# Two-layer gated cross-attention decoder with a routed last stage: set-up work on ScalarE, layer 1's keys on VectorE, weight splits in layer 0, six tiles in the chain's banks

## The chip, the core and the metric

The kernel runs on one core of a Trainium2 chip. A core has TensorE (PE: matmuls and transposes, with PEld for its weight loads), VectorE (DVE), ScalarE (ACT), GpSimd (POOL) and SyncE (SP, which here issues DMAs), each with an instruction queue of its own that runs in order, and which meet through semaphores. The metric is the device time of one execution in microseconds (us), lower is better; the time before is the median of three runs, and the profile is that of one execution.

## What is computed

Two batches of T = 512 tokens with D = 128 features pass through two layers. Each layer adds a gated cross-attention to a 154-row context and then a gated second part:

```python
x = x + tanh(g_xattn[0]) * xattn0(layernorm(x), ctx)      # 16 heads of 8, then relu MLP 128 -> 256 -> 128
x = x + tanh(g_ffn[0])   * ffn0(layernorm(x))             # int weights / 127; silu(gate) * up, hidden 384
x = x + tanh(g_xattn[1]) * xattn1(layernorm(x), ctx)      # 16 heads, scores clipped to +-10000, then Wo
x = x + tanh(g_ffn[1])   * moe(layernorm(x))              # 8 experts of 344, top 2 per token

def moe(x):
    topk_w, topk_idx = top_k(x @ Ws + bs, 2);  w = softmax(topk_w)
    combine = sum(one_hot(topk_idx, 8) * w[..., None], axis=1)
    h = silu(einsum('td,edf->tef', x, Wg)) * einsum('td,edf->tef', x, Wu)
    return einsum('ted,te->td', einsum('tef,efd->ted', h, Wd), combine)
```

All eight experts are computed for all tokens, and the weights of the chosen two make the sum.

## The kernel before

**Units.** The 16 heads lie in four groups j of four heads. A unit is one layer, batch and group: u = l*8 + b*4 + j, so units 0 to 7 are layer 0 (batch 0, then 1) and 8 to 15 layer 1. Each unit goes through a chain of steps:

- `stack.l.j` writes the keys of group j into `k_st`, one copy per head, each masked to its head's rows by `head_mask` (four instructions, L408; both batches at once). Layer 0's four are VectorE's, layer 1's four GpSimd's.
- `scan.u.k` (k = 0 to 7): TensorE makes scores, VectorE takes the row maxima (L788). Two PSUM banks (0 and 1) take turns.
- `shift.u`: VectorE splits the maxima in two parts (`mx_parts`, L801 and L802), TensorE transposes them (L975), ScalarE copies them into the query rows (`q_st`, L585), so that the next matmuls give scores less their maximum.
- `exps.u.t` (t = 0 to 4): TensorE makes transposed scores in banks 2 and 3, ScalarE exponentiates them (L592). In layer 1 `clamp.u.t` (VectorE, L808) bounds them.
- `values.u` multiplies with the values (bank 4; ScalarE copies out, L598), `share.u` turns the result back and divides by the sum of weights (L814, L817).

**Between units.** `norm`/`normed` are the layernorms by half batches (VectorE L753, L756, L765; the reciprocal root on GpSimd, L497 and L498), `turn` transposes them (TensorE L943, a copy on ScalarE), `query` projects them (ScalarE's `qk_hi` L579, VectorE's remainder `qk_lo` L774, then three DMAs of SP into `q_st`); `join` collects a batch's heads, then `mlp_up`, `mlp_down`, `ffn_up`, `ffn_down` in layer 0 and `out_proj` in layer 1. `bias` adds an output bias into x on GpSimd (L511). `scale_q`, `ctx_r`, `v_ones` and `values_in` are set-up: scaled query weights, a repeated context, and the value matrices copied out of PSUM (L722, L728). All are on VectorE.

**Experts.** The experts' up and gate weights (padded to 352 hidden rows each: 22 tiles of 128 rows, 44 with both batches) come by `load.0` and `load.1`, and `load.2` brings the down weights. `split.n` (n = 0 to 7) takes a 128x704 piece apart into a rounded high part (ScalarE, `w_hi`, L651) and the rest (GpSimd, `w_lo`, L528). A tile is `up.n` (six 128x512 matmuls: high by high, low by high, high by low, for gate and for up; ScalarE's tanh L665; VectorE's two products L882 and L895 into `e_h`), `weigh.n` (GpSimd multiplies with the routing weights, one or two instructions, L543) and `down.n` (four matmuls into the batch's sum, eight instructions in the trace). `route` and `comb` make the routing weights: logits, the top two, a transpose, and 16 DMAs that spread them over partitions.

**Banks.** Banks 6 and 7, `G_BANK`, are the banks through which the whole chain of norm, query, MLP and projections runs, by turns. The first `EARLY` = 10 up tiles use them as well: their gate takes one and their up the other. Later tiles use banks 0 to 3, which the scans and exps have left by then, two tiles at a time.

```python
if n < EARLY:
    wait_g_full(act, g_turn[step])
    gate_in_psum = g_bank(g_turn[step])
else:
    act.wait_ge(eg_full, n - EARLY + 1)
    gate_in_psum = ps[:, A_BANK[n % 2], :]
```

**What sets the order.** The table `ORDER` lists the steps of each engine (`tensor`, `vector`, `scalar`, `gpsimd`), and every engine runs its own list top to bottom. SP follows the tensor list: it issues the DMAs of `keys`, `query`, `load` and `comb` in that order, and a wait of one holds those behind it. Layer 0's last part and layer 1's expert stage are tied to memory too: `w_raw0` and `w_lo0` lie where layer 0's queries and keys lie, so that `load.0` waits for the last read of those; `w_raw1` lies where the integer weights `f_int` of layer 0's FFN lie, so that it waits for `ffn_w` (L742) having read them. Every matmul is issued by the helper `mm`, line 912, so TensorE's rows are told apart by tile names.

```python
if w == 0:
    sp.wait_ge(e_full, 5 * L0_UNITS)
    sp.wait_ge(f_ready, 1)
to = e_down[:] if w == 2 else w_raw[w][:]
sp.dma_start(to, a["experts"][:, w, :]).then_inc(ld_experts[w], 16)
```

Of the kernel before, what the change touches and what calls it, by code (L numbers as in the profile page):

```python
# [49 lines left out]
def units():  # L50
# [6 lines left out]
        scale_q keys.0 norm.0.0.0 normed.0.0.0 norm.0.0.1 norm.0.1.0 turn.0.0.0 normed.0.0.1 query.0.0.0  # L57
        turn.0.0.1 query.0.0.1 turn.0.1.0 norm.0.1.1 normed.0.1.0 stack.0.0 query.0.1.0 normed.0.1.1 v_ones
        ctx_r turn.0.1.1 stack.0.1 stack.0.2 scan.0.0 scan.0.1 scan.0.2 scan.0.3 scan.0.4 scan.0.5 query.0.1.1
        scan.0.6 scan.0.7 keys.1 scan.1.0 scan.1.1 shift.0 scan.1.2 stack.0.3 scan.1.3 scan.1.4 exps.0.0  # L60
        scan.1.5 values_in.0 exps.0.1 exps.0.2 scan.1.6 scan.1.7 exps.0.3 scan.2.0 exps.0.4 scan.2.1 rests.0
# [5 lines left out]
        scan.5.1 stack.1.2 shift.4 scan.5.2 values.3 exps.4.0 scan.5.3 ffn_w exps.4.1 scan.5.4 scan.5.5 exps.4.2
        stack.1.3 scan.5.6 share.3 scan.5.7 exps.4.3 scan.6.0 exps.4.4 rests.4 join.0.0.0 scan.6.1 values.4
        shift.5 mlp_up.0.0 scan.6.2 join.0.0.1 exps.5.0 exps.5.1 scan.6.3 scan.6.4 mlp_down.0.0 mlp_up.0.1
        exps.5.2 scan.6.5 share.4 normed.1.0.0 norm.1.0.0 normed.1.0.1 exps.5.3 scan.6.6 mlp_down.0.1 scan.6.7  # L70
# [1139 lines left out]
```

## Time and profile before

| | us |
|---|---|
| median of three runs | 294.14 (294.06 to 294.14) |
| the profiled execution | 294.03 |
| its span | 292.0 |
| TensorE busy | 253.7 (87%), 1372 instructions |
| VectorE busy | 213.6 (73%), 561 |
| GpSimd busy | 126.7 (43%), 123 |
| ScalarE busy | 117.9 (40%), 229 |
| PE share of the chain that ended last | 68% (VectorE 22%) |

The span is the time from the first to the last instruction of the profile, and 2.03 us lie around it. The stages follow each other in it: set-up and the first scans up to about 34 us, layer 0 up to about 105 us (its second batch's FFN overlaps with layer 1's first units), layer 1's attention up to about 180 us, and the experts' tiles up to the end. Each stage has its own limit, so the shares of the whole say little; the rows further down are read by stage.

### The profile page before, as it was taken

How to read it: one execution, taken by the hardware profiler on the slowest of the kernel's cores; microseconds unless marked ns; L12 is line 12 of the kernel's file. 1: busy time of each engine (PE TensorE's matmuls, PEld its weight loads, DVE VectorE, ACT ScalarE, POOL GpSimd, SP SyncE). 2: the span in 40 equal slices, each digit the busy share in tenths (PEclk: the TensorE clock that was granted, in tenths of full speed). 3: DMA queues.
4: the chain of work that ended last, by engine and by line, in shares of the span. 5: the costliest groups of instructions: out<-in, count | busy, mean ns of one | idle time of the engine just before them, and what ended most of it. 6: DMA issues, size and time to landing. Idle time of an engine off the chain costs nothing.

```text
span 292.0 us, 4202 instructions
## 1 busy us (share of the span) xinstructions
PE 253.7 (87%) x1372; PEld 183.8 (63%) x1372; DVE 213.6 (73%) x561; ACT 117.9 (40%) x229; POOL 126.7 (43%) x123
## 2 busy tenths in 40 slices
PE   1458799999997889889697898879999999999995
PEld 0236354568753767545454454668888888989884
DVE  2898977768872799898899877786477566473572
ACT  2212355575546354667465562320323233121230
POOL 5710049902020110142911045661568877483880
PEclk9999899999999999999899999995999999999999
DMA  5352720000006940041000040100111121111000
GB/s 143 67 109 72 219 33 0 0 3 1 0 2 128 395 177 2 1 89 22 1 0 0 18 131 0 36 9 29 36 40 37 44 66 36 38 51 58 2 0 36
DMA packets 10568, 15.57 MB, mean 53 GB/s; under 512 B 2210, under 2 KB 7716, under 8 KB 10164
## 3 DMA queue, kind: packets, MB, share of 16 engines
q1 hardware_dynamic: 9600, 14.92, 18.3%
q10 hardware_dynamic: 948, 0.40, 0.5%
q8 instruction: 11, 0.18, 0.3%
q14 instruction: 9, 0.07, 0.1%
HBM read 10.63 MB, written 0.56 MB: 38 GB/s over the span
## 4 chain that ended last, share of the span: by engine, by line
PE 68%; DVE 22%; issue 4%; ACT 3%; DMA 1%; POOL 1%; ACTq 1%; DVEq 0%; POOLq 0%
PE ps L912 62%; DVE mx L788 5%; DVE ex L808 3%; DVE xn L765 3%; PE ps L1018 2%; DVE k_st L408 2%; PE ps L975 2%; DMA bq<-in_bq 1%; DVE mx_parts L801 1%; DVE stats L753 1%; DVE qk_lo L774 1%; DVE mx_parts L802 1%; PE ps L943 1%; DVE o_tok L882 1%; PE ps L1028 1%
## 5 line engine op out<-in xcount | busy, mean ns | idle before, releaser
L543 POOL TENSOR_TENSOR e_h<-e_h,q_st 128x512 f32<-128x512 f32 (+3 forms) x55 | 71.0, 1290 | 50.5 <-DVE e_h L895 46.2
L788 DVE TENSOR_REDUCE mx<-ps 128x2 f32<-128x308 f32 x128 | 56.6, 472 | 13.5 <-PE ps L912 11.5
L912 PE MATMUL ps<-k_st,q_st 128*128 128x308 f32 x128 | 48.5, 413 | 5.9 <-DVE mx L788 5.6
L592 ACT ACTIVATE ex<-ps 128x512 f32<-128x512 f32 x80 | 45.2, 601 | 14.6 <-PE ps L912 13.7
L912 PEld LDWEIGHTS ps<-e_down,e_h 128*128 128x128 f32 x352 | 43.6, 197 | 1.7
L912 PE MATMUL ps<-e_down,e_h 128*128 128x128 f32 x352 | 43.7, 280 | 0.0
L912 PEld LDWEIGHTS ps<-k_st,q_st 128*128 128x128 f32 x128 | 25.6, 205 | 21.8 <-DVE mx L788 13.2
L912 PE MATMUL ps<-qk_hi,w_hi 128*128 128x512 f32 x88 | 37.5, 426 | 1.9 <-DVE o_tok L882 1.5
L912 PE MATMUL ps<-qk_lo,w_hi 128*128 128x512 f32 x88 | 35.3, 401 | 0.0
L912 PE MATMUL ps<-qk_hi,w_lo 128*128 128x512 f32 x88 | 35.2, 400 | 0.0
L912 PE MATMUL ps<-q_st,k_st 128*128 128x512 f32 x80 | 33.8, 449 | 1.0 <-ACT ex L592 0.5
L497 POOL TENSOR_SCALAR rstd<-mv 128x2 f32<-128x2 f32 x16 | 3.6, 225 | 68.5 <-DVE mv L756 68.5
L882 DVE SCALAR_TENSOR_TENSOR o_tok<-o_tok,ps 128x512 f32<-128x512 f32 x22 | 15.1, 687 | 20.4 <-ACT o_tok L665 20.4
L665 ACT ACTIVATE o_tok<-ps 128x512 f32<-128x512 f32 x22 | 13.2, 599 | 39.2 <-PE ps L912 39.2
L665 ACT ACTIVATE xn<-ps 128x512 f32<-128x512 f32 x22 | 13.2, 598 | 30.4 <-PE ps L912 30.4
L882 DVE SCALAR_TENSOR_TENSOR xn<-xn,ps 128x512 f32<-128x512 f32 x22 | 15.1, 687 | 10.9 <-ACT xn L665 10.8
L912 PEld LDWEIGHTS ps<-qk_hi,w_hi 128*128 128x128 f32 x88 | 16.8, 191 | 7.5 <-issue 4.0
L912 PEld LDWEIGHTS ps<-q_st,k_st 128*128 128x128 f32 x80 | 15.0, 195 | 9.5 <-ACT q_st L585 4.2
L912 PEld LDWEIGHTS ps<-qk_hi,w_lo 128*128 128x128 f32 x88 | 16.8, 191 | 4.1
L528 POOL TENSOR_TENSOR w_lo<-w_raw,w_hi 128x704 fp32r<-128x704 f32 x8 | 13.5, 1692 | 13.5 <-ACT w_hi L651 13.5
L912 PEld LDWEIGHTS ps<-qk_lo,w_hi 128*128 128x128 f32 x88 | 16.9, 192 | 3.1 <-issue 0.2
L808 DVE TENSOR_SCALAR ex<-ex 128x1024 f32<-128x1024 f32 (+1 forms) x24 | 16.2, 697 | 1.7 <-ACT ex L592 1.7
(108 smaller groups left out, 384.3 us busy)
## 6 DMA issues: line engine op xcount, KB each, us to landing
q_st<-comb_rows SPq DMA_DIRECT2D x16, 256.0 KB, 3.2
w_raw<-in_experts SPq DMA_DIRECT2D x2, 1408.0 KB, 7.5
...
e_down<-in_experts SPq DMA_DIRECT2D x1, 1408.0 KB, 11.8
...
```

The source lines that it names most:

```text
L408: last = engine.tensor_tensor(k_st[l][:, j, b, to:to + G * width].rearrange("p (g c) -> p g c", g=G), keys.unsqueeze(1).broadcast_to([128, ...
L528: nc.gpsimd.tensor_tensor(w_lo[w][:, cols], w_raw[w][:, cols], w_hi[w][:, cols].bitcast(F32), ALU.subtract).then_inc(split_lo, 1)
L543: ins = nc.gpsimd.tensor_tensor(h, h, comb_row[first:end, m % ROW_SLOTS, :], ALU.mult)
L592: nc.scalar.activation(ex[:, u % 2, t, :], ps[:, E_BANK[n % 2], :], ACT.Exp).then_inc(e_read, 1)
L665: nc.scalar.activation(e_sg[n % 2], gate_in_psum, ACT.Tanh, scale=0.5).then_inc(e_tanh, 1)
L765: nc.vector.tensor_scalar(xn[:, b, q, :], x[:, b * QT + q, :], mv[:, b, q, 0:1], rstd[:, b, q:q + 1], ALU.subtract, ALU.mult).then_inc(xn_ ...
L788: nc.vector.tensor_reduce(mx[:, u % 2, k // 2, 2 * (k % 2):2 * (k % 2) + 2], ps[:, A_BANK[n % 2], 0:2 * S].rearrange("p (h s) -> p h s", h=2),
L808: nc.vector.tensor_scalar(w, w, float(np.exp(-FLOOR)), 1.0, ALU.max, ALU.min).then_inc(clamped, 1)
L882: nc.vector.scalar_tensor_tensor(e_sg[n % 2], e_sg[n % 2], 1.0, gate_in_psum, ALU.add, ALU.mult)\
L912: return nc.tensor.matmul(o, lhsT, rhs, start=start, stop=stop, skip_group_check=True)
L975: last = nc.tensor.transpose(tr[0:2 * G, q * 128:(q + 1) * 128], mx_parts[:, u % 2, q, :, :].rearrange("p a g -> p (a g)"), ident[:])
L1018: last = nc.tensor.transpose(tr[:, q * 128:(q + 1) * 128], pv[:, u % 2, q * 128:(q + 1) * 128], ident[:])
```

## The change

1. **ScalarE takes set-up.** `scale_q`, `ctx_r`, `values_in` and `stack.0.1` to `stack.0.3` go from VectorE to ScalarE. A stack step is eight ACTIVATEs there (a copy scaled by a column of `head_mask`: four of 128x2x154 and four of 128x2x32, both batches at once); `values_in` is five copies in place of nine.
2. **VectorE takes layer 1's keys.** `stack.1.0` to `stack.1.3` go from GpSimd to VectorE, in the same four-instruction form. GpSimd keeps the fill of `q_st`'s last rows for layer 1, which follows them.
3. **The weights are split during layer 0.** `w_raw0` and `w_lo0` get a place of their own and `e_down` takes the shared one. So `load.0` waits for nothing, `load.1` for `ffn_w`, `load.2` for layer 0's last exps; all splits but two run in layer 0 on GpSimd, all eight on ScalarE.
4. **`EARLY` is 6**, so tiles 6 to 9 use banks 0 to 3.
5. **The table** of all four engines is written anew.

The core of the diff:

```diff
-EARLY = 10
+EARLY = 6
...
     "scalar": """
...
-        query.1.1.1 split.0 shift.10 split.1 exps.10.0 values.9 exps.10.1 exps.10.2 exps.10.3 exps.10.4 shift.11
...
+        exps.5.4 shift.6 ffn_up.0.0.1 turn.1.0.1 split.0 ffn_up.0.1.0 values.5 ffn_up.0.0.2 exps.6.0 split.1
+        ffn_up.0.1.1 exps.6.1 ffn_up.0.1.2 exps.6.2 exps.6.3 split.2 exps.6.4 split.3 split.4 turn.2.0.0 split.5
...
-        w_raw0, w_lo0 = weight_parts(0)
+        e_down = sb("e_down", [128, ET * 128])
...
+        w_raw, w_lo = zip(*[weight_parts(w) for w in range(2)])
...
                 if step[0] == "load":
                     w = step[1]
-                    if w == 0:
+                    if w == 1:
+
+                        sp.wait_ge(f_ready, 1)
+                    if w == 2:
 
                         sp.wait_ge(e_full, 5 * L0_UNITS)
-                        sp.wait_ge(f_ready, 1)
...
+                    if l:
+
+                        sp.wait_ge(zeroed, 3)
                     for r, src in enumerate((qk_hi, qk_lo, qk_hi)):
...
-                    if j == J - 1:
-                        for l in range(2):
-                            pool.wait_ge(k_ready[l], J)
-                        nc.gpsimd.memset(q_st[1][96:128, :, :, :].bitcast(U32), 0).then_inc(zeroed, 1)
-                        pool.wait_ge(zeroed, 3)
+                if step == ("stack", 1, J - 1):
+
+                    pool.wait_ge(*before)
+                    pool.wait_ge(k_first, 1)
+                    pool.wait_ge(k_ready[0], J - 1)
+                    pool.wait_ge(k_ready[1], J)
+                    nc.gpsimd.memset(q_st[1][96:128, :, :, :].bitcast(U32), 0).then_inc(zeroed, 1)
...
+                elif kind == "scale_q":
+                    act.wait_ge(ld_q, 32)
+                    nc.scalar.mul(wq[:], wq[:], SCALE)
+                    nc.scalar.mul(bq[:], bq[:], SCALE).then_inc(q_scaled, 1)
...
+                elif step in STACKED_BY_ACT:
+                    _, l, j = step
+                    wait_keys(act, l)
+                    keys = k_rows[l][:, j, :].rearrange("p (b c) -> p b c", b=B)
+                    for first, to, width in STACK:
+                        for g in range(G):
+                            last = nc.scalar.activation(
+                                k_st[l][:, j, :, to + g * width:to + (g + 1) * width],
+                                keys[:, :, first:first + width], ACT.Identity, scale=head_mask[:, g:g + 1])
+                    last.then_inc(k_ready[l], 1)
```

**VectorE ahead of the first scan.** `xn` is a normed token tile, `k_st` the stacked keys, `mx` the scan's maxima. Before (two steps, `stack.0.0` and `stack.0.1`, stand ahead of the first L788):

```order
L774 SCALAR_TENSOR_TENSOR qk_lo<-ps,bq,qk_hi 128x256
L765 TENSOR_SCALAR xn<-x,mv,rstd 128x128 x2
L408 TENSOR_TENSOR k_st<-q_st,head_mask 128x616
L408 TENSOR_TENSOR k_st<-q_st,head_mask 128x128
L408 TENSOR_TENSOR k_st<-q_st,head_mask 128x616
L408 TENSOR_TENSOR k_st<-q_st,head_mask 128x128
L765 TENSOR_SCALAR xn<-x,mv,rstd 128x128 x2
L408 TENSOR_TENSOR k_st<-q_st,head_mask 128x616
L408 TENSOR_TENSOR k_st<-q_st,head_mask 128x128
L408 TENSOR_TENSOR k_st<-q_st,head_mask 128x616
L408 TENSOR_TENSOR k_st<-q_st,head_mask 128x128
L788 TENSOR_REDUCE mx<-ps 128x2 x2
```

In the changed kernel only `stack.0.0` stands there:

```order
L791 SCALAR_TENSOR_TENSOR qk_lo<-ps,bq,qk_hi 128x256
L770 BN_STATS stats<-x 128x6 x2
L773 BN_AGGR mv<-stats 128x2 x2
L782 TENSOR_SCALAR xn<-x,mv,rstd 128x128 x2
L734 TENSOR_TENSOR k_st<-q_st,head_mask 128x616
L734 TENSOR_TENSOR k_st<-q_st,head_mask 128x128
L734 TENSOR_TENSOR k_st<-q_st,head_mask 128x616
L734 TENSOR_TENSOR k_st<-q_st,head_mask 128x128
L782 TENSOR_SCALAR xn<-x,mv,rstd 128x128 x2
L805 TENSOR_REDUCE mx<-ps 128x2 x2
```

The second stack of the list before (`stack.0.1`) is ScalarE's now, and so are the two behind it.

**GpSimd's splits.** `w_lo` is the low part of the expert weights, `rstd` the layernorms' reciprocal root, `e_h` a weighed tile. Before, they follow all norms of layer 0 and layer 1's first norm:

```order
L498 TENSOR_TENSOR rstd<-rstd,mhalf 128x2
L528 TENSOR_TENSOR w_lo<-w_raw,w_hi 128x704 x4
L511 TENSOR_TENSOR x<-x,bias_out 128x512 x2
L528 TENSOR_TENSOR w_lo<-w_raw,w_hi 128x704 x2
L497 TENSOR_SCALAR rstd<-mv 128x2
L498 TENSOR_TENSOR rstd<-rstd,mhalf 128x2
L497 TENSOR_SCALAR rstd<-mv 128x2
L498 TENSOR_TENSOR rstd<-rstd,mhalf 128x2
L543 TENSOR_TENSOR e_h<-e_h,q_st 128x512
L528 TENSOR_TENSOR w_lo<-w_raw,w_hi 128x704
```

In the changed kernel the first six lie between the norms of layer 0's end and layer 1's start (the two `rstd` pairs in the middle are `norm.2.0.0` and `norm.2.0.1`, which layer 1's first queries need):

```order
L532 TENSOR_TENSOR w_lo<-w_raw,w_hi 128x704
L525 MEMSET q_st 32x4096
L499 TENSOR_SCALAR rstd<-mv 128x2
L500 TENSOR_TENSOR rstd<-rstd,mhalf 128x2
L499 TENSOR_SCALAR rstd<-mv 128x2
L500 TENSOR_TENSOR rstd<-rstd,mhalf 128x2
L532 TENSOR_TENSOR w_lo<-w_raw,w_hi 128x704 x5
L516 TENSOR_TENSOR x<-x,bias_out 128x512
L499 TENSOR_SCALAR rstd<-mv 128x2
```

Four norms (batch 1's) that stood ahead of these splits stand behind them now, and the fill of `q_st`'s last rows stands behind `split.0`.

**TensorE between the last projection and the routing of batch 1.** `wo`/`o_t` is `out_proj`, `qk_hi`/`w_hi` an up tile, `e_down`/`e_h` a down tile, `ident`/`xn` the transposes `turn.3.1.0` and `turn.3.1.1`, `ws` the routing's logits. Before:

```order
L912 MATMUL ps<-wo,o_t 128x128 x2
L912 MATMUL ps<-qk_hi,w_hi 128x512
L912 MATMUL ps<-qk_lo,w_hi 128x512
L912 MATMUL ps<-qk_hi,w_lo 128x512
L912 MATMUL ps<-qk_hi,w_hi 128x512
L912 MATMUL ps<-qk_lo,w_hi 128x512
L912 MATMUL ps<-qk_hi,w_lo 128x512
L943 MATMUL ps<-ident,xn 128x128 x2
L912 MATMUL ps<-e_down,e_h 128x128 x8
L943 MATMUL ps<-ident,xn 128x128 x2
L912 MATMUL ps<-e_down,e_h 128x128 x4
L912 MATMUL ps<-ws,xt 128x8 x4
```

In the changed kernel two down tiles stand between that projection and an up tile (`up.8`, the six rows), and another two down tiles between the turns:

```order
L929 MATMUL ps<-wo,o_t 128x128 x2
L929 MATMUL ps<-e_down,e_h 128x128 x8
L929 MATMUL ps<-qk_hi,w_hi 128x512
L929 MATMUL ps<-qk_lo,w_hi 128x512
L929 MATMUL ps<-qk_hi,w_lo 128x512
L929 MATMUL ps<-qk_hi,w_hi 128x512
L929 MATMUL ps<-qk_lo,w_hi 128x512
L929 MATMUL ps<-qk_hi,w_lo 128x512
L960 MATMUL ps<-ident,xn 128x128 x2
L929 MATMUL ps<-e_down,e_h 128x128 x8
L960 MATMUL ps<-ident,xn 128x128 x2
L929 MATMUL ps<-e_down,e_h 128x128 x4
```

What moved is that `turn.3.1.0` has two more down tiles ahead of it (with `up.7`, which stood there before, now ahead of the projection), and that all steps behind it are the same.

## Rows read from the trace of the kernel before

**Rows 1.** Stretch, length, busy of PE, PEld, DVE, ACT, POOL, granted clock, DMA.

```profile
60.00:90.00 30.00, 29.43 (x178) 21.04 (x176) 22.48 (x73) 17.96 (x40) 3.71 (x8) 1.00 0.01 1
120.00:168.00 48.00, 39.53 (x201) 22.85 (x201) 43.35 (x131) 30.25 (x58) 14.44 (x12) 0.96 0.11 20
168.00:207.00 39.00, 34.41 (x181) 25.65 (x180) 27.74 (x71) 12.05 (x25) 20.67 (x18) 0.91 0.12 38
```

**Rows 2.** VectorE up to its first scan: start, us, engine, line, operation, [idle before <-releaser].

```profile
6.80 0.29 DVE L698 TENSOR_SCALAR wq<-wq 128x256 f32<-128x256 f32 x1 [4.12 <-DMA bq<-in_bq]
...
18.83 1.91 DVE L408 TENSOR_TENSOR k_st<-q_st,head_mask 128x616 fp32r<-128x616 f32 x4
20.66 0.47 DVE L788 TENSOR_REDUCE mx<-ps 128x2 f32<-128x308 f32 x1
```

**Rows 3.** Groups by line: busy us, mean ns of one, idle before and releaser.

```profile
L641 ACT ACTIVATE dl<-dl 128x4 f32<-128x4 f32 x2 | 0.4, 206 | 7.1 <-DVE dl L856 7.1
L592 ACT ACTIVATE ex<-ps 128x512 f32<-128x512 f32 x80 | 45.2, 601 | 14.6 <-PE ps L912 13.7
```

**Rows 4.** Groups of the splits.

```profile
L651 ACT CAST w_hi<-w_raw 128x704 fp32r<-128x704 f32 x8 | 5.9, 778 | 0.0
L528 POOL TENSOR_TENSOR w_lo<-w_raw,w_hi 128x704 fp32r<-128x704 f32 x8 | 13.5, 1692 | 13.5 <-ACT w_hi L651 13.5
```

**Rows 5.** Layer 1, VectorE's `mx_parts` beside GpSimd's splits, timeline.

```profile
124.41 1.68 POOL L528 TENSOR_TENSOR w_lo<-w_raw,w_hi 128x704 fp32r<-128x704 f32 x1 [4.42 <-ACT w_hi L651]
124.45 1.67 DVE L802 TENSOR_TENSOR mx_parts<-mx,mx_parts 128x16 fp32r<-128x16 f32 x1
...
131.34 0.17 DVE L802 TENSOR_TENSOR mx_parts<-mx,mx_parts 128x16 fp32r<-128x16 f32 x1
...
138.75 1.54 DVE L801 CAST mx_parts<-mx 128x16 fp32r<-128x16 f32 x1
140.32 1.19 DVE L802 TENSOR_TENSOR mx_parts<-mx,mx_parts 128x16 fp32r<-128x16 f32 x1
...
142.15 0.60 PE L975 MATMUL ps<-ident,mx_parts 128*8 128x128 f32 x4 [2.41 <-DVE o_tok L817]
```

**Rows 6.** Short stretches, columns as in rows 1.

```profile
143.30:146.70 3.40, 3.29 (x11) 2.97 (x12) 2.27 (x6) 1.38 (x4) 2.69 (x2) 0.50 0.00 0
194.00:196.00 2.00, 0.46 (x4) 0.17 (x3) 2.00 (x3) 0.00 (x0) 1.79 (x3) 1.00 0.00 0
197.90:204.70 6.80, 6.80 (x27) 6.22 (x28) 4.45 (x26) 0.69 (x2) 0.91 (x2) 0.50 0.03 11
```

**Rows 7.** The closing stretch around batch 1's last norm, timeline.

```profile
190.89 0.60 DVE L765 TENSOR_SCALAR xn<-x,mv,rstd 128x128 f32<-128x128 f32 x2
...
193.23 4.01 POOL L543 TENSOR_TENSOR e_h<-e_h,q_st 64x512 f32<-64x512 f32 x3
...
193.40 2.52 DVE L765 TENSOR_SCALAR xn<-x,mv,rstd 128x128 f32<-128x128 f32 x2
...
194.72 0.30 PE L943 MATMUL ps<-ident,xn 128*128 128x128 f32 x1 [0.60 <-DVE xn L765]
```

**Rows 8.** The last link of the chain of waits: start, us, what ran.

```profile
207.39 81.17 PE ps L912 x498
```

**Rows 9.** Groups of an up tile's products and of `weigh`.

```profile
L882 DVE SCALAR_TENSOR_TENSOR xn<-xn,ps 128x512 f32<-128x512 f32 x22 | 15.1, 687 | 10.9 <-ACT xn L665 10.8
L543 POOL TENSOR_TENSOR e_h<-e_h,q_st 128x512 f32<-128x512 f32 (+3 forms) x55 | 71.0, 1290 | 50.5 <-DVE e_h L895 46.2
```

**Rows 10.** `ffn_w`, the exps behind which `split.1` will stand, and two load groups (median us to landing).

```profile
62.04 0.55 DVE L742 TENSOR_SCALAR f_w<-w_raw 128x768 f32<-128x768 int32 x1
...
77.48 1.08 ACT L592 ACTIVATE ex<-ps 128x512 f32<-128x512 f32 x2
...
w_raw<-in_experts SPq DMA_DIRECT2D x2, 1408.0 KB, 7.5
e_down<-in_experts SPq DMA_DIRECT2D x1, 1408.0 KB, 11.8
```

More of the change, by code:

```diff
@@ L56 @@
     "tensor": """
[L57 to L61, printed above, removed]
@@ L67 @@
[L67 to L70, printed above, removed]
-        scan.7.0 exps.5.4 norm.1.0.1 turn.1.0.0 rests.5 ffn_up.0.0.0 scan.7.1 shift.6 ffn_up.0.0.1 scan.7.2
@@ L107 @@
-        down.43 weigh.34 weigh.35 weigh.36 weigh.37 weigh.38 weigh.39 weigh.40 weigh.41 weigh.42 weigh.43
-        finish.1
+        norm.0.0.0 normed.0.0.0 keys.0 normed.0.0.1 norm.0.0.1 norm.0.1.0 turn.0.0.0 query.0.0.0 scale_q
+        turn.0.0.1 query.0.0.1 norm.0.1.1 turn.0.1.0 query.0.1.0 normed.0.1.0 normed.0.1.1 stack.0.0 v_ones
+        scan.0.0 scan.0.1 turn.0.1.1 ctx_r scan.0.2 scan.0.3 query.0.1.1 scan.0.4 scan.0.5 stack.0.1 stack.0.2
+        scan.0.6 scan.0.7 keys.1 scan.1.0 scan.1.1 shift.0 scan.1.2 stack.0.3 scan.1.3 values_in.0 scan.1.4
@@ new lines @@
+        scan.4.4 scan.4.5 exps.3.1 scan.4.6 share.2 stack.1.1 scan.4.7 exps.3.2 exps.3.3 scan.5.0 scan.5.1
+        exps.3.4 rests.3 scan.5.2 scan.5.3 stack.1.2 shift.4 values.3 exps.4.0 scan.5.4 exps.4.1 ffn_w scan.5.5
+        share.3 scan.5.6 rests.4 scan.5.7 exps.4.2 scan.6.0 exps.4.3 scan.6.1 join.0.0.0 exps.4.4 scan.6.2
+        scan.6.3 mlp_up.0.0 stack.1.3 scan.6.4 scan.6.5 values.4 shift.5 mlp_down.0.0 join.0.0.1 scan.6.6
+        scan.6.7 exps.5.0 exps.5.1 mlp_up.0.1 exps.5.2 share.4 norm.1.0.0 rests.5 scan.7.0 normed.1.0.0
@@ new lines @@
+        clamp.8.2 values.8 exps.9.0 norm.2.1.0 scan.10.2 ffn_down.1.1 scan.10.3 clamp.9.0 normed.2.1.0 exps.9.1
+        scan.10.4 norm.2.1.1 exps.9.2 exps.9.3 turn.2.1.0 scan.10.5 exps.9.4 scan.10.6 query.1.1.0 scan.10.7
+        scan.11.0 turn.2.1.1 rests.9 share.8 clamp.9.1 scan.11.1 scan.11.2 normed.2.1.1 values.9 clamp.9.2
+        clamp.10.0 query.1.1.1 scan.11.3 scan.11.4 shift.10 bias.2.1 scan.11.5 clamp.10.1 scan.11.6 exps.10.0
+        scan.11.7 exps.10.1 share.9 exps.10.2 exps.10.3 scan.12.0 exps.10.4 shift.11 scan.12.1 rests.10
@@ L109 @@
+        weigh.29 weigh.30 weigh.31 finish.0 weigh.32 weigh.33 weigh.34 weigh.35 weigh.36 weigh.37 weigh.38
+        weigh.39 weigh.40 weigh.41 split.0 weigh.42 finish.1 weigh.43 split.1 split.2 split.3 split.4 split.5
+        split.6 split.7
     """,
     "vector": """
-        scale_q norm.0.0.0 norm.0.0.1 keys.0 normed.0.0.0 normed.0.0.1 norm.0.1.0 ctx_r query.0.0.0 v_ones
-        turn.0.0.0 norm.0.1.1 query.0.0.1 normed.0.1.0 stack.0.0 normed.0.1.1 stack.0.1 scan.0.0 scan.0.1
-        turn.0.0.1 query.0.1.0 scan.0.2 scan.0.3 turn.0.1.0 scan.0.4 scan.0.5 turn.0.1.1 scan.0.6 scan.0.7
@@ new lines @@
+        stack.1.3 scan.5.2 scan.5.3 scan.5.4 scan.5.5 share.3 scan.5.6 scan.5.7 scan.6.0 scan.6.1 shift.5
+        scan.6.2 scan.6.3 ffn_w scan.6.4 scan.6.5 mlp_down.0.0 norm.1.0.0 scan.6.6 scan.6.7 share.4 normed.1.0.0
+        scan.7.0 mlp_down.0.1 norm.1.0.1 shift.6 turn.1.0.0 turn.1.0.1 scan.7.1 normed.1.0.1 ffn_up.0.0.0
+        ffn_up.0.0.1 scan.7.2 scan.7.3 ffn_up.0.1.0 ffn_up.0.0.2 scan.7.4 scan.7.5 ffn_up.0.1.1 turn.2.0.0
+        ffn_down.0.0 scan.7.6 norm.2.0.0 ffn_up.0.1.2 share.5 normed.2.0.0 scan.7.7 shift.7 ffn_down.0.1
```

307 lines of the change are left out of this document (147 added, 160 removed).

## Prediction

> **What bounds the kernel now.** I read the busy times by stretch first, then the chain of waits, then single timelines at the places that the change touches. The stages have different limits. In layer 0's middle, 60 to 90 us, TensorE is busy 29.43 of 30.00 us, VectorE 22.48, ScalarE 17.96 and GpSimd 3.71 [rows 1]. That stage is TensorE's. In layer 1's attention, 120 to 168, VectorE has 43.35 of 48.00 and TensorE 39.53: that is VectorE's stage. In the closing stretch, 168 to 207, neither is full (34.41 and 27.74 of 39.00). From 207.39 on the chain of waits is one link of TensorE alone, 81.17 us long [rows 8]: the remaining up and down tiles back to back. A step saved in a stage counts there only if it is on that stage's limit. All sums are made against the profiled execution, 294.03 us, which is 0.11 under the median of the three runs (294.14). About 0.2%, 0.6 us, is what a measurement of this kernel can tell from no change.
>
> **A. The opening: 0 (from -3 to +3).** VectorE's first scan begins at 20.66, right behind a stack step of 1.91 us [rows 2]. That step is ScalarE's now, and so are the scaled query weights (the larger piece 0.29, rows 2) and two small copies. So the first scan may come 1.91 us earlier, with the small ones up to 3. What is late next is ScalarE's queue. The trace has no masked copy of 128x2x154 on ScalarE, so I bound it: below by the 0.206 us of a 128x4 operation, above by the 0.601 us of a 128x512 one [rows 3]. Eight of them make a step of 1.6 to 4.8 us. On the straight line between the two rows (308 and 64 elements) it is 4 x 0.44 + 4 x 0.25 = 2.8 us, which I take. ScalarE runs one such step ahead of the last turn of the first norm, one ahead of `keys.1`, and one between the exps of unit 1; whoever waits for its copies there waits with it: the query of batch 1, and TensorE's next scores. And VectorE gets 4 x 1.91 = 7.6 us back, the stacks of layer 1, which stand among the scans of layer 0's units; there VectorE is not the limit [rows 1]. A lead at the start that meets a full TensorE from 60 us on should be kept, but I expect it eaten before that by ScalarE's queue. The high end is one step of ScalarE on the path (2.8), the low end the whole lead.
>
> A rule speaks against this part. The Trainium skill, page "ScalarE: Activation LUTs", section "Rules for kernel authors", wants plain multiplications on VectorE and not on ScalarE. No run here shows the pair yet; by the rule the three moved steps are each about 0.9 us dearer (2.8 against 1.91), and the sum would be 2.7 us higher if all of it lay on the path. I don't take that, because VectorE had those steps ahead of its scans and ScalarE mostly has room.
>
> **B. The splits in layer 0: +0.5 (from 0 to +2.5).** They are 13.5 us on GpSimd and 5.9 on ScalarE [rows 4]. GpSimd has 26 us free in 60 to 90 and ScalarE 12 [rows 1], so they hide. If that cover went, they would show where a norm waits: `norm.2.0.0` and `norm.2.0.1` stand in GpSimd's list behind `split.0` and a fill of `q_st`, and `normed.2.0.1` and unit 7's maxima run on VectorE beside `split.1` to `split.5`. Up to 1.5 us are lost each time a short VectorE operation starts beside a split (C); I take one such meeting with a third of its price on the path as 0.5, and as the bound one whole one and 1 us for a late norm.
>
> **C. Layer 1 without the splits: -4 (from -1.5 to -5.5).** `mx_parts` on VectorE takes 0.17 us when it is alone (131.34). Beside the split of 124.41 it takes 1.67, and at 138.75 and 140.32, with the next two GpSimd operations, 1.54 and 1.19 [rows 5]. The excess is 1.50 + 1.37 + 1.02 = 3.9 us, on the engine that limits this stage; TensorE idles 2.41 before the transposes that need them (142.15). The granted clock then falls to half for 3.4 us [rows 6], of which half, 1.7, is lost. Together 5.6. VectorE's slack of 10% in the stage takes some of the 3.9, and `split.6`, which stays in layer 1, can meet a short operation once, so I take 4. The low end is one excess alone.
>
> The rows agree with the Trainium skill, page "SBUF — State Buffer", section "Who interferes with whom": VectorE and GpSimd share one pair of ports as an exclusive lock. By that rule the same price moves to layer 0 and isn't saved; there TensorE is the limit [rows 1], so the sum by it is B's upper end, +2.5 in place of +0.5.
>
> **D. The closing stretch: -7 (from -2 to -9).** TensorE is idle 39.00 - 34.41 = 4.6 us in it [rows 1], and 6.80 us of it run at half clock [rows 6], which costs 3.4 more: 8.0 in all. The worst place is 194 to 196, where TensorE is busy 0.46 us of 2.00. VectorE's last normed tile for batch 1 starts at 193.40 beside a `weigh` of GpSimd (193.23) and takes 2.52 us where the same two operations took 0.60 at 190.89, so 1.9 are lost; TensorE's first turn waits for it until 194.72, and the half clock follows at 197.9 [rows 6, 7]. In the changed order two down tiles and an up tile stand ahead of the first turn and two down tiles between the turns. An up and a down tile together are 81.17 / 35.5 = 2.3 us in the last link (35 up and 36 down tiles by its instructions, 35 x 6 + 36 x 8 = 498, rows 8), so one more of each covers a stall of 2 us. The second source is the banks: a tile in the chain's pair has its gate read by a tanh, 0.601 us for 128x512 [rows 3], and a product, 0.687 [rows 9], before the next tile's gate can be written. That is 1.3 us a tile which other work of TensorE has to cover. Four tiles (6 to 9) leave these banks, so up to 4 x 1.3 = 5 us of the idle time can go by this, and nothing where down tiles stand between. I take all but 1 us of the 8.0. The high gain has one us more for a batch 1 that comes out of layer 1 more evenly; the low end is the 1.5 us idle in 194 to 196 and little else.
>
> **E. The tail: 0.** It has the same tiles. What could hold it is GpSimd: 55 operations of 1.290 us, 71.0 in all for 44 tiles [rows 9], 1.6 a tile, against 81.17 us for the 35 to 36 tiles left, 2.3 a tile. It keeps up.
>
> **Sum.** 0 + 0.5 - 4 - 7 = -10.5, so 294.03 - 10.5 = **283.5 us**.
>
> **The rivals.**
>
> 1. *The closing stretch still starves.* `norm.3.1.1` stands behind `weigh.6` in GpSimd's list and `normed.3.1.1` can again run beside a `weigh`; if TensorE idles as long as at 194 to 196, the half clock follows and D is -2.5. Time: 294.03 + 0.5 - 4 - 2.5 = 288.0. For it: GpSimd is still in the way of the same two steps. Against: the added cover.
> 2. *The opening's lead is kept.* A is -3: 280.5. For it: layer 0 is TensorE's, so an earlier start is carried through. Against: the longer queue of ScalarE.
> 3. *ScalarE becomes the limit of the first units.* A masked copy takes as long as a 128x512 exponential, a step is 4.8 us, three of them are 14.4, and 8 of that lie on the path: 283.5 + 8 = 291.5. For it: the ScalarE rows bound the copy only from above. Against: it has 308 and 64 elements, not 512.
> 4. *Slower: ScalarE blocked by a load.* `split.1` stands in ScalarE's list right behind the first exps of unit 6, ahead of the FFN's tanh and all later exps, and waits for `w_raw1`. Its load waits for `ffn_w` to have read the integers: 62.04 + 0.55, then 7.5 to 11.8 us to land, so 70 to 74.4, against exps that began at 77.48 [rows 10]: 3 us of room. If it lands later than about 88, 10.5 us after ScalarE came to it, the whole gain is gone and the time is above 294.7. That wants `ffn_w` some 13 us later in the new order or a load twice as slow beside the queries' DMAs. The rows speak against it, but nothing bounds where `ffn_w` comes out in time.
>
> That the change doesn't do what it says can be left aside: the lists show the splits, the stacks and the banks moved.
>
> **How the numbers follow.** Forecast 0.46, rival 1 0.22, rival 2 0.15, rival 3 0.07, rival 4 0.10. The likeliest is the forecast, 283.5, whose own terms reach 279 to 287 if two of them err the same way. The range takes in rivals 1 and 2 with 2 us beyond each: 278.5 to 290.5; rivals 3 and 4 are left out, 0.17. Faster by over 0.2%: the forecast, rivals 1 and 2, and rival 3 with 0.04, 0.87. Within 0.2%: 0.02 from rival 3 and 0.01 from rival 4, 0.03. Slower: the rest, 0.10.
>
> **What would show it.** A: the first scan before 20 us, but the first scan of unit 3 no earlier than now; a masked copy of 128x2x154 near 0.44 us. B: no idle time of TensorE over 1 us between 60 and 100. C: `mx_parts` at 0.17 us throughout layer 1 and no half clock there. D: no idle time over 0.5 us between the two turns of batch 1, full clock after 168, and the last link of the chain near 80 us long. It is wrong if the half clock stays in the closing stretch (rival 1), if unit 7 ends later than now (rivals 3 and 4), or if the total moves while none of these places does.

## The result

The changed kernel takes 286.83 us (median of four runs, 284.66 to 287.48) where the kernel before takes 294.14 (294.06 to 294.47). The ratio is 0.9736, with a 95% interval of 0.9682 to 0.9790. Here and below a median is over all executions of a kernel, while a ratio and its interval leave out those more than 1.5% above the fastest of their kernel, so that the two can differ. The change is worth 7.3 us in these medians. The profiled execution is the fastest of the four, 284.66 us with a span of 282.9, and it is 9.4 us under the profiled one of before.

Busy time of the changed kernel in the stretches of [rows 1] (stretch, length, busy of PE, PEld, DVE, ACT, POOL, granted clock, DMA):

```profile
60.00:90.00 30.00, 27.55 (x159) 18.93 (x157) 22.44 (x64) 20.58 (x42) 14.16 (x14) 0.97 0.15 53
120.00:168.00 48.00, 42.17 (x206) 24.42 (x205) 42.19 (x136) 25.33 (x51) 4.69 (x7) 0.93 0.10 27
168.00:207.00 39.00, 37.37 (x213) 28.53 (x212) 31.51 (x77) 15.55 (x31) 24.31 (x21) 1.00 0.10 37
```

Read them against [rows 1]. GpSimd's splits are now in the first row (14.16 in place of 3.71), and of those in the second one is left, at 121.31. TensorE has lost 1.9 us of work in the first stretch, and the granted clock there is 0.97. The third has 37.37 in place of 34.41 at full clock. The last link of the chain of waits (start, us, what) answers to [rows 8]; it has one up tile less:

```profile
199.76 79.96 PE ps L929 x492
```

What the first stretch lost is one meeting. These are VectorE's, GpSimd's and TensorE's rows around `normed.2.0.1`, from timelines of the changed kernel; the second row is the second of VectorE's two operations by itself:

```profile
84.46 3.56 DVE L782 TENSOR_SCALAR xn<-x,mv,rstd 128x128 f32<-128x128 f32 x2 [1.21 <-POOL rstd L500]
86.19 1.83 DVE L782 TENSOR_SCALAR xn<-x,mv,rstd 128x128 f32<-128x128 f32 x1
...
84.50 8.72 POOL L532 TENSOR_TENSOR w_lo<-w_raw,w_hi 128x704 fp32r<-128x704 f32 x5
...
86.41 0.30 PE L960 MATMUL ps<-ident,xn 128*128 128x128 f32 x1 [0.51 <-DVE xn L782]
88.07 0.48 PE L960 MATMUL ps<-ident,xn 128*128 128x128 f32 x1 [1.36 <-DVE xn L782]
```

The two operations together take 0.57 to 0.60 us where nothing holds them. They start 0.04 us ahead of the five splits, and yet each of them lasts as long as a split (1.81 and 1.83 us); TensorE waits 0.51 us for the first and 1.36 for the second. The granted clock is at half right after:

```profile
87.95:91.37 3.42, 3.17 (x7) 2.23 (x8) 0.94 (x3) 2.48 (x6) 3.28 (x2) 0.50 0.38 109
152.80:159.60 6.80, 5.61 (x19) 3.81 (x19) 4.74 (x29) 0.79 (x3) 0.00 (x0) 0.50 0.01 2
```

The second row lies behind the turns and the routing of batch 0, where TensorE idles 1.05 and 1.29 us. The kernel before had 3.41 us of half clock in layer 1, the changed one has 6.83. But the profiled execution of before had another such stretch in the opening, where closing_alone (below), whose lists are those of before up to there, had full clock (second row):

```profile
34.02:37.43 3.41, 3.41 (x15) 0.98 (x13) 2.86 (x7) 1.20 (x3) 0.00 (x0) 0.50 0.77 152
...
34.02:37.43 3.41, 3.21 (x20) 1.52 (x19) 3.27 (x8) 1.80 (x6) 0.00 (x0) 1.00 0.86 149
```

The milestones of the profiled executions (us from the span's start) place the gains: the first scan on VectorE, the start of unit 6's and of unit 8's exps, the end of unit 15's last copy of values, the last transpose of `comb.1`, TensorE's end, the time of that execution, and where its granted clock was at half (start, and length in brackets).

| kernel | first scan | unit 6 exps | unit 8 exps | unit 15 values | comb.1 | PE ends | time | half clock |
|---|---|---|---|---|---|---|---|---|
| before | 20.66 | 77.48 | 104.05 | 179.99 | 207.11 | 288.54 | 294.03 | 34.0 (3.4), 143.3 (3.4), 197.9 (6.8) |
| changed | 17.30 | 74.69 | 104.51 | 178.85 | 199.49 | 279.71 | 284.66 | 88.0 (3.4), 152.8 (6.8) |
| after_again | 16.72 | 74.16 | 105.52 | 181.27 | 201.92 | 282.14 | 287.08 | 87.2 (6.8), 124.8 (3.4), 155.5 (6.8) |
| closing_alone | 20.55 | 75.45 | 101.99 | 179.73 | 199.96 | 280.19 | 285.55 | 141.3 (3.4) |
| old_closing | 17.01 | 74.75 | 104.55 | 177.11 | 203.89 | 285.31 | 290.27 | 88.0 (3.4), 152.8 (6.8), 193.8 (6.8) |
| guard1 | 17.45 | 75.54 | 102.52 | 177.02 | 197.64 | 277.87 | 282.81 | 154.0 (6.8) |
| guard_all | 17.65 | 74.79 | 101.78 | 175.03 | 194.81 | 275.01 | 279.95 | 152.6 (3.4) |
| late_splits | 17.57 | 79.65 | 106.63 | 183.79 | 204.43 | 284.65 | 289.58 | 74.9 (3.4), 156.8 (6.8) |
| late_guard | 16.95 | 75.41 | 102.40 | 182.34 | 204.63 | 284.66 | 289.60 | 140.7 (3.4), 154.3 (10.2), 198.7 (3.4) |
| dve_stacks | 19.54 | 77.16 | 104.15 | 179.96 | 200.62 | 280.85 | 285.80 | 154.4 (10.2) |

From before to changed: 3.4 us of lead at the first scan; none left at unit 8 (0.5 behind); 1.1 ahead at unit 15; 7.6 ahead at `comb.1`; 8.8 at TensorE's end. So 6.5 us come from the closing stretch, 1.2 from the tail's one tile less, and 1.6 from layer 1. Against closing_alone, which had no half clock before 141, the changed kernel is 2.5 us behind at unit 8.

### The profile page after: what moved, and what is told of

The parts are those of the page before. It is cut to its first block and busy times, and to the rows that moved or that the text cites. A ratio compares the mean times of both kernels' runs of the same rounds, so it can differ in the third digit from the quotient of the medians.

```text
span 282.9 us, 4238 instructions
## 1 busy us (share of the span) xinstructions
PE 252.3 (89%) x1372; PEld 182.1 (64%) x1372; DVE 208.1 (74%) x543; ACT 129.1 (46%) x267; POOL 117.1 (41%) x107
## 5 line engine op out<-in xcount | busy, mean ns | idle before, releaser
L929 PE MATMUL ps<-k_st,q_st 128*128 128x308 f32 x128 | 49.3, 418 | 4.0 <-DVE mx L805 3.3
L929 PEld LDWEIGHTS ps<-e_down,e_h 128*128 128x128 f32 x352 | 42.2, 192 | 1.4
L929 PE MATMUL ps<-e_down,e_h 128*128 128x128 f32 x352 | 42.6, 275 | 0.0
L929 PEld LDWEIGHTS ps<-k_st,q_st 128*128 128x128 f32 x128 | 25.0, 201 | 21.5 <-DVE mx L805 13.3
L929 PE MATMUL ps<-q_st,k_st 128*128 128x512 f32 x80 | 34.5, 455 | 1.9 <-ACT q_st L624 1.6
L704 ACT ACTIVATE o_tok<-ps 128x512 f32<-128x512 f32 x22 | 13.2, 601 | 31.4 <-PE ps L929 31.4
L929 PEld LDWEIGHTS ps<-q_st,k_st 128*128 128x128 f32 x80 | 15.1, 195 | 10.5 <-ACT q_st L624 6.4
L782 DVE TENSOR_SCALAR xn<-x,mv,rstd 128x128 f32<-128x128 f32 x32 | 16.6, 589 | 3.3 <-POOL rstd L500 3.2
L929 PE MATMUL ps<-ex,v_rest 128*128 128x512 f32 x32 | 17.7, 636 | 0.0
```

What stands on the lines that cost most here:

```text
L704: nc.scalar.activation(e_sg[n % 2], gate_in_psum, ACT.Tanh, scale=0.5).then_inc(e_tanh, 1)
L782: nc.vector.tensor_scalar(xn[:, b, q, :], x[:, b * QT + q, :], mv[:, b, q, 0:1], rstd[:, b, q:q + 1], ALU.subtract, ALU.mult).then_inc(xn_ ...
L929: return nc.tensor.matmul(o, lhsT, rhs, start=start, stop=stop, skip_group_check=True)
```

## The experiments

The kernels of one group ran on one chip with the kernel before: 293.77 us beside the first group, 293.71 beside the second, 294.00 beside the third (medians; single executions from 289.5 to 295.9). In the cuts of the lists below, `...` and steps that belong to other engines are left out.

### First group: which part carries the gain

**closing_alone.** The kernel before, with the changed order from `up.0` on.

```diff
-EARLY = 10
+EARLY = 6
...
-        ... up.5 join.1.1.0 join.1.1.1 out_proj.1.0 up.6 down.0 out_proj.1.1 up.7 turn.3.1.0 down.1 down.2 turn.3.1.1
+        ... up.5 join.1.1.0 up.6 out_proj.1.0 join.1.1.1 up.7 out_proj.1.1 down.0 down.1 up.8 turn.3.1.0 down.2 down.3 turn.3.1.1
```

> The kernel before up to up.0 on every engine, then the changed kernel's closing order with six tiles in the chain's banks; the splits stay where they were before (split.6 and split.7 among the first weighings). Theory: the closing stretch and the up tile done ahead of comb.1 carry most of the gain; they move the third gap (comb.1's lead over the last values of unit 15) by about 6.5 us and the last link by 1.2, so 286 to 288. Rival: the closing gain needs the weights split early, since split.6 and split.7 still stand in GpSimd's way there: 290 to 292.

Measured: 287.87 us (285.55 to 289.38), ratio 0.987 (0.979 to 0.995). The theory holds: 5.9 us in the medians (3.8 by the ratio) are had without touching the first two thirds of the kernel, where the changed kernel beside it, below, gains 6.6 (4.9 by the ratio). The runs of the two overlap: without the wait of guard1 the first two thirds of the change bring nothing that shows on top. In the table, from unit 15's values to `comb.1` it takes 20.2 us, the kernel before 27.1 and the changed one 20.6. `split.6` and `split.7` in GpSimd's way did not keep the gain away.

**old_closing.** The reverse: the changed kernel up to `up.0`, then the order of before with ten tiles in the chain's banks.

```diff
-EARLY = 6
+EARLY = 10
...
-        ... out_proj.1.1 down.0 down.1 up.8 turn.3.1.0 down.2 down.3 turn.3.1.1
+        ... out_proj.1.1 up.7 turn.3.1.0 down.1 down.2 turn.3.1.1
```

> The changed kernel up to up.0, then the closing order of before with ten tiles in the chain's banks. Theory: what the first parts of the change bring is small, since the profile after has unit 8 no earlier and unit 15 only 1.1 us earlier: 292 to 294. Rival: layer 1 without splits is worth the 4 us of the forecast and a run without a half clock there shows it: 288 to 290.

Measured: 291.49 us (290.24 to 292.38), ratio 0.9965 (0.9925 to 1.0006): half a microsecond under the theory's range and far from the rival. The first two thirds of the change are worth 2.3 us in the medians and 1.0 by the ratio, whose interval takes in no change at all. Its timeline of TensorE and a window show the old stall again, with the half clock behind it:

```profile
192.10 0.30 PE L970 MATMUL ps<-ident,xn 128*128 128x128 f32 x1 [0.82 <-DVE xn L792]
193.34 0.33 PE L970 MATMUL ps<-ident,xn 128*128 128x128 f32 x1 [0.95 <-DVE xn L792]
...
193.80:200.60 6.80, 6.80 (x27) 6.11 (x27) 4.16 (x27) 1.25 (x4) 2.08 (x2) 0.50 0.14 39
```

In the changed kernel VectorE's same norm still meets a weighing and takes 1.78 and 1.43 us, and TensorE waits once, 0.69 us, with no half clock behind it:

```profile
187.76 1.78 DVE L782 TENSOR_SCALAR xn<-x,mv,rstd 128x128 f32<-128x128 f32 x2
187.86 1.29 POOL L547 TENSOR_TENSOR e_h<-e_h,q_st 128x512 f32<-128x512 f32 x1
...
191.07 1.43 DVE L782 TENSOR_SCALAR xn<-x,mv,rstd 128x128 f32<-128x128 f32 x2
...
192.40 0.49 PE L960 MATMUL ps<-ident,xn 128*128 128x128 f32 x2 [0.69 <-DVE xn L782]
```

**guard1.** The changed kernel; GpSimd's `split.1` waits for the norm that it met.

```diff
                     pool.wait_ge(split_hi, n + 1)
+                    if n in (1,):
+                        pool.wait_ge(xn_done, QH * (normed_no[("normed", 2, 0, 1)] + 1))
```

> The changed kernel; GpSimd's split.1 also waits until normed.2.0.1 has been written (one semaphore wait, no other instruction). Theory: the 3.56 us of that norm beside split.1 (0.59 alone), TensorE's 1.36 us of waiting behind it and the half clock at 88 us cost the opening's lead of some 3.5 us; with the guard the norm takes 0.6 and units 8 onward start 3 us earlier: 282 to 284.5. Rival: layer 1 has its own limit and eats the lead, or the half clock comes at another place: 285.5 to 287.5, as without the guard.

Measured: 283.06 us (280.57 to 283.59), ratio 0.9694 (0.9618 to 0.9769). The changed kernel beside it, below, took 287.22, and no run of the one reaches a run of the other. The theory holds. One wait, which holds five splits back by some 0.8 us, is worth 4.2 us. Of these the trace shows 2.8 to 4.4 between unit 6's and unit 8's first exps, which take 27.0 us here, 29.8 in the changed kernel and 31.4 in after_again; the two longer ones have 3.4 and 6.8 us of half clock behind the held norm. The norm takes its 0.60 and TensorE waits for ScalarE at most 0.35 in that place:

```profile
85.30 0.60 DVE L784 TENSOR_SCALAR xn<-x,mv,rstd 128x128 f32<-128x128 f32 x2 [1.21 <-POOL rstd L500]
...
88.10 0.67 PE L931 MATMUL ps<-xt,wq 128*128 128x256 f32 x2 [0.35 <-ACT xt L653]
```

**after_again.** The changed kernel once more, with no edit.

> The changed kernel once more, as the level for the others. The first four runs lay between 284.7 and 287.5, where those of before lie within 0.4 of each other. Theory: the runs differ in where the half clock falls, so the granted clock of a run goes with its time and the spread comes again, 284.5 to 287.5. Rival: the spread was a chip's or a moment's, and these runs lie within 0.5 of each other.

Measured: 287.22 us (285.06 to 287.70), ratio 0.983 (0.976 to 0.991). The spread comes again. The two profiled executions of this one kernel differ by 2.4 us at TensorE's end; the second has 6.83 us of half clock at 87 instead of 3.41 and 3.41 more at 125. Beside the kernel before on this chip the change is worth 6.6 us in the medians (4.9 by the ratio), so the 9.4 us between the first two profiled executions has a lucky one in it.

### Second group: on the meetings and the opening

**guard_all.** Three waits more.

```diff
-                    if n in (1,):
-                        pool.wait_ge(xn_done, QH * (normed_no[("normed", 2, 0, 1)] + 1))
+                    if n in (1, 6):
+                        pool.wait_ge(xn_done, QH * (normed_no[("normed", 2, n // 6, 1)] + 1))
...
+                    if n in (6, 7):
+                        pool.wait_ge(xn_done, QH * (normed_no[("normed", 3, 1, n - 6)] + 1))
```

> The kernel with the wait at split.1, and three more of the kind: split.6 waits for normed.2.1.1, weigh.6 and weigh.7 for the two halves of normed.3.1. Theory (each meeting of GpSimd with these norms costs its excess): 1.37 us at 121 (1.96 against 0.59) with TensorE waiting 1.25, and 0.6 twice in the closing stretch: 281 to 282.5 against the 283.1 of guard1. Rival: the excess lies beside other work: 282.8 to 283.5.

Measured: 282.19 us (279.42 to 283.83), ratio 0.9588 (0.952 to 0.966). The runs overlap with guard1's, so the further 1 us isn't shown by the times. The traces show 0.8 of it: from unit 15's values to `comb.1` it takes 19.8 us, the changed kernel and guard1 20.6. All norms behind the opening take 0.59 to 0.60 in its trace.

**late_splits.** The splits back in layer 1.

```diff
-        exps.5.4 shift.6 ffn_up.0.0.1 turn.1.0.1 split.0 ffn_up.0.1.0 values.5 ffn_up.0.0.2 exps.6.0 split.1 ...
+        exps.5.4 shift.6 ffn_up.0.0.1 turn.1.0.1 ffn_up.0.1.0 values.5 ffn_up.0.0.2 exps.6.0 ...
...
+        query.1.1.0 turn.2.1.1 query.1.1.1 split.0 shift.10 split.1 values.9 ... shift.11 split.2 ... exps.11.4 split.3 split.4 split.5 ...
```

> The changed kernel with all eight splits put back on ScalarE and GpSimd to the places in layer 1 that they had before; loads, stacks, banks and closing order as changed. Theory: the opening's lead lives through unit 7 (unit 8's exps 2 to 3 us earlier than in the changed kernel), and the meetings in layer 1 come back and cost 3 to 4: 285.5 to 288, no different from the changed kernel's 287.2. Rival 1: layer 1 without splits is worth nothing, and this is as fast as guard1: 282.5 to 284. Rival 2: layer 1 is worth more than the lead: above 289.

Measured: 289.64 us (288.75 to 293.11), ratio 0.989 (0.982 to 0.996): above the theory, as rival 2, but not for its reason. Without `split.0` ahead of it, the fill of `q_st` came earlier and met another norm (VectorE's and GpSimd's rows):

```profile
70.61 3.68 DVE L784 TENSOR_SCALAR xn<-x,mv,rstd 128x128 f32<-128x128 f32 x2 [0.55 <-POOL rstd L502]
70.63 3.51 POOL L527 MEMSET q_st<- 32x4096 uint32 x1
...
74.37 0.41 PE L962 MATMUL ps<-ident,xn 128*128 128x128 f32 x2 [2.79 <-DVE xn L784]
```

A fill, which reads nothing, holds VectorE for its whole 3.51 us just as a split does, and TensorE stood 2.79 us. So the total says nothing on layer 1, but the trace does: its half clock in layer 1 is as long as guard1's (6.8 us), and from unit 8's exps to unit 15's values it takes 77.2 us where guard1 takes 74.5. At like clock the splits there cost 2.7 us more than in guard1's order. late_guard repeats the run without the fill's meeting.

**dve_stacks.** guard1, with the stacks of the opening back on VectorE.

```diff
-        STACKED_BY_ACT = [("stack", 0, j) for j in range(1, J)]
+        STACKED_BY_ACT = []
...
-        norm.0.1.1 normed.0.1.0 stack.0.0 normed.0.1.1 scan.0.0 scan.0.1
+        norm.0.1.1 normed.0.1.0 stack.0.0 normed.0.1.1 stack.0.1 scan.0.0 scan.0.1 ... scan.1.1 stack.0.2 ... scan.1.5 stack.0.3
```

> guard1 with stack.0.1 to stack.0.3 back on VectorE (the first ahead of the first scan, the others among the scans of unit 0 and 1, as before); scale_q, ctx_r and values_in stay with ScalarE. Theory: the first scan comes 1.9 us later, near 19.3, and layer 0 carries that and the 3.8 us among its scans in part: 285 to 287. Rival: the opening is bound elsewhere and TensorE has caught up by unit 6: 282.5 to 284.

Measured: 286.21 us (285.02 to 286.98), ratio 0.9755 (0.971 to 0.981). The theory holds in the medians: 3.1 us over guard1, with no overlap of runs, though on another chip, and by the ratios 1.8 with intervals that overlap. In the table the first scan is 2.1 us later than guard1's, and units 6 and 8 are 1.6; the rest comes in layer 1, beside a half clock that is 3.4 us longer. So the moved stacks are worth 1.6 us by the trace, and the 3.1 has clock in it.

**route_cover.** guard1, with two scans moved in TensorE's order.

```diff
-        turn.3.0.0 exps.13.4 turn.3.0.1 share.12 route.0 clamp.13.2 rests.13 scan.15.0 shift.14 exps.14.0 exps.14.1 values.13 scan.15.1
+        turn.3.0.0 exps.13.4 scan.15.0 turn.3.0.1 scan.15.1 share.12 route.0 clamp.13.2 rests.13 shift.14 exps.14.0 exps.14.1 values.13
```

> guard1 with two scans of unit 15 (scan.15.0 and scan.15.1) moved on TensorE between the turns and the routing of batch 0, where it idles 1.05 and 1.29 us ahead of a half clock of 6.83 us at 154. Theory: the idle time is what the half clock follows, so it goes or shrinks to 3.4, and the time falls by 1.5 to 3: 280 to 281.5. Rival: the half clock comes there or elsewhere all the same, and only the 0.8 us of cover are gained: 282 to 283.5.

Measured: 284.21 us (280.06 to 285.76), ratio 0.969 (0.963 to 0.975). In the profiled execution, the fastest of the six (280.06), the half clock shrinks to 3.4 us, as the theory had it; but one comes at 152.6 all the same, and the median, with other executions at a lower granted clock, is no better than guard1's. The theory falls. The idle times only shrink to 0.82 and 1.15:

```profile
149.46 0.44 PE L967 MATMUL ps<-ident,xn 128*128 128x128 f32 x2 [0.82 <-DVE qk_lo L806]
151.18 0.63 PE L1045 MATMUL ps<-ident,pv 128*128 128x128 f32 x4 [1.15 <-DVE qk_lo L806]
```

### Third group: what was left open

**late_guard.** late_splits, with the fill behind the norm.

```diff
+                    pool.wait_ge(xn_done, QH * (normed_no[("normed", 1, 0, 1)] + 1))
                     pool.wait_ge(k_first, 1)
```

> late_splits, whose fill of q_st's rows on GpSimd (3.51 us) met normed.1.0.1 (3.68 us instead of 0.6) and was followed by a half clock at 74.9; here the fill waits until that norm is written. Layer 0 is then free of both meetings, as in guard1, and only layer 1 has the splits. Theory: unit 8's exps come near 102, as in guard1, and layer 1's two holds of 1.4 us (mx_parts) cost 2 to 3: 285 to 286.5 against guard1's 283.1. Rival: the holds lie beside other work: 282.5 to 284, so that moving the splits was worth nothing in itself.

Measured: 288.73 us (286.20 to 290.20), ratio 0.985 (0.978 to 0.992). Layer 0 does as expected: unit 8's exps at 102.40, guard1's at 102.52. With the splits in layer 1 it takes 5.7 us more than guard1 (on another chip), about twice what was expected. In the table 5.4 us come between unit 8 and unit 15, and 1.7 more up to `comb.1`. VectorE's two held operations, TensorE's wait behind the second and the half clock that follows:

```profile
126.86 1.58 DVE L821 CAST mx_parts<-mx 128x16 fp32r<-128x16 f32 x1
...
136.82 1.62 DVE L822 TENSOR_TENSOR mx_parts<-mx,mx_parts 128x16 fp32r<-128x16 f32 x1
...
139.07 0.60 PE L998 MATMUL ps<-ident,mx_parts 128*8 128x128 f32 x4 [1.25 <-DVE o_tok L837]
...
140.70:144.10 3.40, 3.40 (x14) 2.90 (x12) 2.49 (x10) 1.84 (x4) 1.23 (x1) 0.50 0.00 0
```

The holds are 2 x 1.4 us, near the 2.7 of late_splits. The rest goes with half clock that guard1 doesn't have: 3.4 us each at 141 and 199, and 3.4 more around 154.

**old_closing6.** old_closing with six tiles in the chain's banks.

```diff
-EARLY = 10
+EARLY = 6
```

> The changed kernel up to up.0, then the closing order of before, but with six tiles in the chain's banks instead of ten. Theory: order and banks both count, the order more (the half clock at 193.8 follows the idle turns): 289 to 291, against 291.5 with ten tiles and 287.2 as changed. Rival 1: the banks carry it: 287 to 288.5. Rival 2: only the order: 291 to 292.

Measured: 291.39 us (290.29 to 293.41), ratio 0.997 (0.992 to 1.001), against 291.49 with ten tiles. Rival 2: the banks bring nothing in the old order; the order carries the closing's gain. The new order with ten tiles in those banks was not run.

**pool_stacks.** guard1, with layer 1's stacks back on GpSimd.

```diff
-        scan.3.3 stack.1.0 scan.3.4 stack.1.1 ...
+        scan.3.3 scan.3.4 ...
...
-        norm.0.0.0 norm.0.0.1 norm.0.1.0 norm.0.1.1 bias.0.0 bias.0.1 ...
+        norm.0.0.0 norm.0.0.1 norm.0.1.0 norm.0.1.1 bias.0.0 stack.1.0 stack.1.1 stack.1.2 bias.0.1 stack.1.3
```

> guard1 with layer 1's four stack steps back on GpSimd (16 instructions, 12.3 us by the profile of before), placed as before between the two biases of layer 0; VectorE's 7.6 us of them go. Theory: VectorE is not the limit of layer 0, so nothing or up to 1 us faster: 282 to 283.5. Rival: GpSimd's stacks hold VectorE's mx_parts in units 2 to 4 and cost more than VectorE's own: 284 to 285.5.

Measured: 284.43 us (282.19 to 285.53), ratio 0.971 (0.964 to 0.977). The median lies with the rival, 1.4 us over guard1, and the holds that it named are there (0.17 alone), but the runs overlap. The traces put the size at 1.1: from unit 0's to unit 8's first exps, at full clock in both, it takes 74.7 us and guard1 73.6. Two of the held operations:

```profile
45.90 1.09 DVE L836 CAST mx_parts<-mx 128x16 fp32r<-128x16 f32 x1
...
52.65 1.21 DVE L836 CAST mx_parts<-mx 128x16 fp32r<-128x16 f32 x1
```

**guard_cover.** guard_all and route_cover together: the waits of the one and the two moved scans of the other.

> guard_all and route_cover together: the four waits and the two scans moved. Theory: both gain what they gained in the profiled runs and add up, with a half clock in some runs: 280 to 282.5 as the median. Rival: the median follows the half clocks and not the 1 us saved: 282.5 to 284.5.

Measured: 281.67 us (279.09 to 284.36), ratio 0.960 (0.954 to 0.967). It is inside the theory's range and beats the kernel before and the changed one, but isn't to be told from guard_all. The spread goes with the clock: 279.09 us at a mean granted clock of 1.0, 280.62 at 0.988, 284.36 at 0.970.

## Why the prediction held, and where its steps missed

The forecast of 283.5 us was 3.3 under the measured median, inside its range and 1.2 under the profiled execution; the gain was 7.3 where 10.5 was forecast. Rival 1's 288.0 lies nearer to the median than the forecast does, though what it named, a closing stretch that starves and loses its clock, did not come. (The range's upper end, 290.5, is 2.5 above rival 1 and not 2.) The 0.6 us that the prediction took as the least change to be told was too little: single executions of the kernel before went from 289.5 to 295.9. Its steps compare with the runs as follows.

**A, the opening: forecast 0, and about that came.** The bound of a masked copy was well chosen: eight of them take 2.82 us, the 2.8 that the line between the two rows gave. The first scan came 3.4 us earlier, and most of that lead was gone by unit 0's first exps. ScalarE's queue ate a part of it, as the prediction had it: a copy `xt` of batch 1 stands behind the stack step, and TensorE waits 1.46 us for it. Where the rest went is not shown.

```profile
17.07 2.82 ACT L590 ACTIVATE k_st<-q_st,head_mask 128x308 fp32r<-128x308 f32 x8
...
17.30 0.86 DVE L805 TENSOR_REDUCE mx<-ps 128x2 f32<-128x308 f32 x2
...
20.29 0.76 PE L929 MATMUL ps<-xt,wq 128*128 128x256 f32 x1 [1.46 <-ACT xt L651]
```

These exps come at 28.07 against 28.89 before and 28.47 in closing_alone. Unit 6's first exps are 2.8 ahead of [rows 10], but 2.0 of that is the half clock that the profiled kernel before had at 34.0: closing_alone, with the same order and without it, is at 75.45, and the changed kernel at 74.69, 0.8 ahead. So rival 2, the whole lead kept, did not hold. One sign of A did not come true: unit 3's first scan, which was to come no earlier, began at 37.85 against 42.06 before and 40.02 in closing_alone. In the new order the stacks on ScalarE are still worth 1.6 us by the trace (dve_stacks); the smaller set-up steps were not tried alone. The Trainium skill, page "ScalarE: Activation LUTs", section "Rules for kernel authors", wants multiplications on VectorE. The rows agree for the instruction, 2.82 against the 1.91 of [rows 2]; for the kernel the measurement decides the other way, since VectorE had the step ahead of its first scan.

**B, the splits in layer 0: forecast +0.5, bound +2.5, measured +4.2.** The mechanism and the very norm were named; the size was taken too small. The step priced a meeting at the 1.5 us of one split. Here one norm started with five of GpSimd's splits, and each of its two operations was held behind one of them, 2.97 us in all, and a half clock followed, which the bound left out. With the wait of guard1 the way from unit 6's to unit 8's exps is 0.5 us longer than in closing_alone (27.0 against 26.5): without the meeting the forecast's +0.5 is what is left. That the profiled changed kernel stands 0.5 behind the kernel before at unit 8, just the sum of A and B, is luck: against closing_alone it is 2.5. By the lock that the Trainium skill states, page "SBUF — State Buffer", section "Who interferes with whom", the price moves to layer 0 with the splits, as the prediction said of it, and the 4.2 us agree.

**C, layer 1: forecast -4, and 1.6 in the profiled execution.** The holds went from `mx_parts` in layer 1, as said (no more than 0.18 throughout), and late_splits shows what their return costs, 2.7 us at like clock. `split.6`, which stayed, met one short operation, as the step allowed: a norm took 1.96 us at 121.36. But from unit 8's exps to unit 15's values the changed kernel needs 74.3 us, the kernel before 75.9. Beside the holds the step had counted on full clock; what came is a half clock of 6.83 us at batch 0's turns and routing, where the kernel before had 3.41 at another place. At like clock the step is nearer: guard_all, with 3.4 us of half clock in layer 1 like the kernel before, needs 73.25, 2.7 less, though one more wait is in that. The prediction's own test for C, no half clock in layer 1, failed. The runs show where it comes, not why: covering part of the idle time ahead of it did not remove it (route_cover).

**D, the closing stretch: forecast -7, measured -5.9 alone and -4.3 on top of the rest** (closing_alone, and after_again against old_closing in the medians). In the profiled execution it is 6.5, and the 1.2 of the tail, which E had at 0, belongs to it, since the up tile was done ahead of `comb.1`. The idle turns and the half clock went together, as forecast, and the norm still met weighings. So the first half of rival 1's mechanism was there, and what made it harmless is the order, since old_closing6 shows that the banks alone don't; that it is the cover of two down tiles and an up tile in it is the likely reading. The second source, the banks, was wrong in the old order: old_closing6 gives 0.1 us.

**The other rivals.** ScalarE became no limit (2.82 a step, not 4.8). `w_raw1` landed at 67.08, and ScalarE came to `split.1` at 75.19: 8 us of room, so rival 4 was far off.
